# A megakernel's recurrence: the keys of the later half of the tokens made by GpSimd ahead of the loop, in place of ScalarE inside it

## The chip, the cores and the metric

One core of one Trainium2 chip runs the whole program in one launch. The time is the device time in microseconds (us), the median of several executions. The profile and its trace come from one further execution, whose own time and span stand in the table below.

## The reference

Two layers, each a gated cross-attention and a gated feed-forward block, over 16 sequences of 128 tokens with 256 features. The change lies in the first half of the second layer, a recurrence with 16 heads of 16 features (mLSTM), computed in its parallel form. Cut to that:

```python
ig = (x @ Wi + bi).transpose(0, 2, 1)[..., None]      # x: queries, keys and values side by side
fg = (x @ Wf + bf).transpose(0, 2, 1)[..., None]
log_f_cum = cumsum(log_sigmoid(fg))
log_D = tril(log_f_cum - log_f_cum^T) + ig^T
max_log_D = jnp.max(log_D, axis=-1, keepdims=True)
D = jnp.exp(log_D - max_log_D)
qk = jnp.einsum('bhsd,bhtd->bhst', qh, kh) / jnp.sqrt(jnp.asarray(dh, q.dtype))
C = qk * D
normalizer = jnp.maximum(jnp.abs(C.sum(-1, keepdims=True)), jnp.exp(-max_log_D))
h = jnp.einsum('bhst,bhtd->bhsd', C / (normalizer + EPS), vh)
hn = per-head layer norm of h, times ln_scale
x = x + jnp.tanh(g_xattn[1]) * hn
```

The queries are the normalised x; keys and values are both the context `ctx_2048`. Before it lies a softmax cross-attention and a mixture of 64 experts, behind it a causal attention and a mixture of 4 experts.

## The kernel before, in words

Every engine has its own instruction queue, worked off in the order in which the program wrote it; engines meet at semaphores that the code sets and waits on by hand. There is no planner: the order of the source is the order of the work. A batch is one sequence of 128 tokens, and `TOKENS` is 1024, half of all tokens, which is eight batches.

The recurrence has two stages. The **scan** (`scan_act`, `scan_dve`, `scan_pool`, `scan_pe`) makes what the loop needs. VectorE takes statistics of the last two chunks of four batches (line 1390), scales their rows (line 1402: a TENSOR_SCALAR with two values per row, eight of them, four to a chunk), fills three buffers of `log_peak` (line 1405), copies the values into `vaug` (line 1407) and clears a bank. TensorE turns the scaled rows into columns (line 1334), ScalarE copies these out (line 1359), and TensorE multiplies them with the gate weights (line 1317), once early for the chunks that are ready and once for the two that were scaled here. VectorE adds the context's share (line 1412), and a serial chain over VectorE and ScalarE gives the running sums and running maxima of the gates. TensorE runs eight products without use behind six steps of that chain (line 1343). GpSimd clears two tiles and lays out `log_gate` (lines 1444 to 1452) and has nothing more to do in the scan.

The **loop** (`cells_pe`, `cells_act`, `cells_dve`, `cells_pool`) runs over the 16 batches. For each batch TensorE makes the scores of keys and queries (line 1509) and the arguments of the decay (line 1499), ScalarE takes four exponentials (line 1581), VectorE multiplies scores and decay in four instructions (line 1647), TensorE weighs the values (line 1518) and turns the result back (line 1527), and ScalarE copies both out (lines 1593 and 1597). The scores of batch n wait for the four multiplications of batch n - 1. GpSimd scales finished groups of four batches from batch 6 on (lines 1707, 1666 to 1694) and adds them to the residual (line 1701); VectorE's statistics of the next block in batch 10 wait for the first of those sums.

The **keys** are the context's columns `ctxT` (features down the partitions, tokens across), once with the odd heads' features at zero and once with the even ones', at the scale 1/4: `parity` holds the factor of every partition, in two columns of one number each. `keys_act` (line 1300) makes them as ScalarE activations over 128x1024, eight in all: two halves of the tokens, two parities, two blocks of 128 features. Pieces 0 to 3, the earlier half, stand in the scan; pieces 4 to 7, the later half, stand at the end of batches 0 to 3 of the loop. TensorE waits for the first four in front of the loop and for all eight at batch 8. SP's loads of the next block, and VectorE's statistics for it, also wait for all eight, as those tiles lie where the context lay.

Other lines that are spoken of: 511 and 1023, row scalings as line 1402 in earlier stages; 665, 1155, 1701, 2458 and 1140, products or sums of two tiles on GpSimd; 1949 and 1951, steps of a root over eight numbers per row on VectorE.

Of the kernel before, what the change touches and what calls it, by code (L numbers as in the profile page):

```python
# [1214 lines left out]

def mlstm_semaphores(k):
    s = k.sems("m", "scale_in var root rows turned f_sums i_sums resets soft ln g neg e_sum e_rows token_sums e_token "
               "log_ready vaug keys gate_high gate_middle gate_rest gate_low peak_high peak_middle peak_rest peak_low "
               "arguments decayed scores product cleared weighted sums_copied turned_back cells squared larger summed rooted near nearest factors scaled scale_ready weighed_cells done")
    return s, [k.sem(f"m_peak_in{i}") for i in range(M_RING)], [k.sem(f"m_gates_in{i}") for i in range(NCHUNK)]  # L1220

# [73 lines left out]

def keys_act(k, m, s, piece):

    half, par, d = piece // 4, piece // 2 % 2, piece % 2
    cols = slice(half * TOKENS, (half + 1) * TOKENS)
    k.nc.scalar.activation(m.keys[:, par, d, cols], k.ctxT[:, d, cols], ACT.Identity, scale=k.parity[:, par:par + 1]).then_inc(s.keys)  # L1300


# [136 lines left out]
def scan_pool(k, m, w, s, before):  # L1439
    pool, own = k.nc.gpsimd, k.pool_steps  # L1440

    first = lambda t: t[:, :].rearrange("p (b t) -> p b t", t=P)[:, :, 0]
    pool.wait_ge(before.added, 2 * NCHUNK)
    pool.memset(w.keep[:, :], 1.0).then_inc(own.tick())
    pool.memset(w.drop[:, :], 0.0).then_inc(own.tick())
    pool.wait_ge(own.sem, own.n)
    pool.memset(first(w.keep), 0.0).then_inc(own.tick())
    pool.wait_ge(own.sem, own.n)
    pool.memset(first(w.drop), LOWEST).then_inc(s.resets)
    pool.tensor_copy(m.log_gate[:, :, :], k.key_rows[:, 0:P].unsqueeze(1).to_broadcast([P, NB, P])).then_inc(own.tick())  # L1450
    pool.wait_ge(own.sem, own.n)
    pool.memset(m.log_gate[0:PARTS, :, :], 1.0).then_inc(s.log_ready)


def cells_sp(k, m, w, s, peak_in, gates_in, finished, block):
# [31 lines left out]
def cells_pe(k, m, w, s, peak_in, gates_in, block):  # L1487
    pe, banks = k.nc.tensor, k.banks
    by_slot = lambda t, i: t.rearrange("p (d i e) s -> p i d (e s)", d=DK, i=SLOTS)[:, i]

    def argument(n, i):
        u = SLOTS * n + i
        out = banks[4 + u % 2]
        if u >= 2:
            pe.wait_ge(s.decayed, u - 1)
        if i == 0:
            pe.wait_ge(peak_in[n % M_RING], PARTS * DMA * (n // M_RING + 1))
            pe.wait_ge(gates_in[n // CHUNK], PARTS * DMA)
        pe.matmul(out[:, :].rearrange("p (d n) -> p d n", d=DK), m.log_gate[:, n, :], by_slot(m.log_peak[n % M_RING], i),
                  start=True, stop=True).then_inc(s.arguments)  # L1500

    def scores(n):
        if n:
            pe.wait_ge(s.product, SLOTS * n)
        for d in range(DK):
            for e in range(2):
                for i in range(SLOTS):
                    rows, cols = slice(32 * i, 32 * i + 32), slice(n * P, (n + 1) * P)
                    last = pe.matmul(banks[i][:, (2 * d + e) * P:(2 * d + e + 1) * P], m.keys[rows, e, d, cols], k.columns[rows, d, cols], start=True, stop=True)
        last.then_inc(s.scores)  # L1510

    def weigh(b):
        pe.wait_ge(s.product, SLOTS * (b + 1))
        if b:
            pe.wait_ge(s.sums_copied, b)
        for i in range(4):
            for tile in range(4):
                last = pe.matmul(banks[6][32 * tile:32 * tile + CD + 1, i * P:(i + 1) * P], m.vaug[:, b, 4 * i + tile, :], w.product[b % 2][:, 4 * i + tile, :],
                                 start=True, stop=True)
        last.then_inc(s.weighted)  # L1520

    def turn_back(b):
        pe.wait_ge(s.sums_copied, b + 1)
        if b:
            pe.wait_ge(s.cells, b)
        for i in range(4):
            last = pe.transpose(banks[7][:, i * P:(i + 1) * P], w.sums[b % 2][:, i * P:(i + 1) * P], k.ident[:, :])
        last.then_inc(s.turned_back)

    pe.wait_ge(s.keys, 4)  # L1530
    pe.wait_ge(s.vaug, 1)
    pe.wait_ge(s.cleared, 1)
    pe.wait_ge(k.constants, 1)
    for n in range(NB + 2):
        if n == 1:
            pe.wait_ge(s.e_rows, 1)
            for j in range(CHUNK):
                last = pe.transpose(banks[7][:, j * P:(j + 1) * P], m.e_rows[:, j * P:(j + 1) * P], k.ident[:, :])
            last.then_inc(s.token_sums)
        if n == 2:  # L1540
            pe.wait_ge(s.e_token, 1)
        if n == NB // 2:
            pe.wait_ge(s.keys, 8)
        if n < NB:
            if n == 0:
                scores(n)
            argument(n, 0)
            argument(n, 1)
            if n:
                scores(n)  # L1550
            argument(n, 2)
            argument(n, 3)
        if n in ROWS_TURNED:
            pe.wait_ge(s.cells, n - 2)
            block.turn_rows(ROWS_TURNED.index(n), banks[7])
        if 1 <= n <= NB:
            weigh(n - 1)
        if n in ROWS_TURNED:
            block.rows_copied(ROWS_TURNED.index(n))
        if n >= 2:  # L1560
            turn_back(n - 2)
# [9 lines left out]
def cells_act(k, m, w, s, block):  # L1571
    act, banks, own = k.nc.scalar, k.banks, k.act_steps

    for n in range(NB + 2):
        if n < NB:
            for i in range(SLOTS):
                u = SLOTS * n + i
                act.wait_ge(s.arguments, u + 1)
                if u >= M_DECAYS:
                    act.wait_ge(s.product, u - M_DECAYS + 1)  # L1580
                act.activation(w.decay[u % M_DECAYS][:, :, :].rearrange("p d n -> p (d n)"), banks[4 + u % 2][:, :], ACT.Exp).then_inc(s.decayed)
        if n == 1:
            act.wait_ge(s.token_sums, 1)
            by_token = banks[7][:, :].rearrange("p (j n h) -> p n j h", j=CHUNK, n=NCHUNK)[:, :, :, 0:CELLS]
            act.copy(m.e_token[:, :, :].rearrange("p (n j) h -> p n j h", n=NCHUNK), by_token).then_inc(s.e_token)
        if n in ROWS_TURNED:
            block.columns(ROWS_TURNED.index(n), banks[7])
        if 1 <= n <= NB:
            b = n - 1
            act.wait_ge(s.weighted, b + 1)  # L1590
            if b >= 2:
                act.wait_ge(s.turned_back, b - 1)
            act.copy(w.sums[b % 2][:, :], banks[6][:, :]).then_inc(s.sums_copied)
        if 2 <= n <= NB + 1:
            b = n - 2
            act.wait_ge(s.turned_back, b + 1)
            act.copy(m.cell[:, b, :, :], banks[7][:, :].rearrange("p (h d) -> p h d", h=CELLS)[:, :, 0:CD + 1]).then_inc(s.cells)
        if n < 4:
            keys_act(k, m, s, 4 + n)
        if n == ROWS_TURNED[-1]:  # L1600
            block.high_part()
        if n in SQUARED_AT:
            square_cells(k, m, s, SQUARED_AT.index(n))
# [251 lines left out]
class FirstInput:  # L1855
# [4 lines left out]

    def loads(self, cells):
        sp, m, s, io = self.k.nc.sync, self.m, self.s, self.k.io
        sp.wait_ge(cells.keys, 8)
        sp.wait_ge(cells.vaug, 1)
        sp.wait_ge(cells.g, 1)
        for dst, src in ((m.vectors[:, :], io["b_vectors"]), (m.head_bias[:, :, :], io["b_head_bias"]), (m.swap_bias[:, :, :], io["b_swap_bias"]),
                         (m.bo[:, :], io["b_bo"].broadcast_to([P, D]))):
            sp.dma_start(dst, src).then_inc(s.small_in, DMA)
        sp.dma_start(m.rope[:, :, :], io["b_rope"]).then_inc(s.tables_in, DMA)
        sp.dma_start(m.mask[:, :], io["b_mask"]).then_inc(s.tables_in, DMA)  # L1870
        for split, whole, landed in ((m.split_qk, self.k.qk_parts, self.ring["qk_in"]), (m.split_v, self.k.v_parts, self.ring["v_in"])):
            for i in range(2):
                sp.dma_start(split[i][:, :].bitcast(F32), whole[0, i]).then_inc(landed[0], DMA)

    def stats(self, cells):
        dve, s = self.k.nc.vector, self.s
        dve.wait_ge(cells.done, 1)
        dve.wait_ge(cells.keys, 8)
        two_norms_dve(self.k, self.m, s, self.k.resid[:, 0:CHUNK, :])

    def root(self):
# [930 lines left out]
```

## Time and profile before

| | |
|---|---|
| median of 3 executions | 1625.28 us (1619.21 to 1625.7) |
| the profiled execution's own time | 1626.83 us |
| its span in the trace | 1625.4 us |
| TensorE, matmul / weight load | 1548.8 us (95%) / 1252.1 us (77%) |
| VectorE | 1092.4 us (67%) |
| ScalarE | 983.4 us (61%) |
| GpSimd | 663.5 us (41%) |
| mean granted TensorE clock | 0.978 of full |

The shares are means over stages that differ much. The scan runs from about 893 to 920 us, the loop to about 994 us. In the rows, PE is TensorE, DVE is VectorE, ACT is ScalarE and POOL is GpSimd; L1402 is line 1402. A duration on an engine contains the time in which a started instruction is held up, so the same instruction can show two durations.

### The profile page before, as it was taken

To read this page: it belongs to the slowest core of one execution; us is meant where nothing else is said; L and a number is where in the kernel's file an instruction comes from. 1 tells how busy PE (TensorE), PEld (TensorE's weight loads), DVE (VectorE), ACT (ScalarE), POOL (GpSimd) and SP (SyncE) were. 2 spreads that over 40 slices of the span, in tenths; PEclk is the share of its full clock that TensorE was granted. 3 is DMA by queue.
4 is the path that set the end of the run, shared out by engine and by line. 5 is a ranking of instruction groups with operands and counts; after the bars stand their busy time and mean duration, and the time that the engine had idled before them with its cause. 6 is when DMAs were issued, how large, how long until landed. Compare 5 with 4: busy or idle time off the path is not lost.

```text
span 1625.4 us, 30345 instructions
## 1 busy us (share of the span) xinstructions
PE 1548.8 (95%) x10892; PEld 1252.1 (77%) x10892; DVE 1092.4 (67%) x2092; ACT 983.4 (61%) x2013; POOL 663.5 (41%) x595
## 2 busy tenths in 40 slices
PE   5799899889999999999999888899999999999999
PEld 3356565478888888888887356788888888888888
DVE  6788788478644446444444778978777868787665
ACT  4588788545433334433333677687787787787553
POOL 3343233133435533333333034677464457555100
PEclk8799999799999999999999999999999999999999
DMA  8877775354344433334440003434434444542320
GB/s 225 237 198 205 178 197 157 113 146 109 96 121 114 114 99 112 102 108 114 114 109 7 11 22 125 135 125 134 126 115 148 134 137 138 171 147 78 79 53 27
DMA packets 115782, 198.32 MB, mean 122 GB/s; under 512 B 17361, under 2 KB 64277, under 8 KB 112809
## 3 DMA queue, kind: packets, MB, share of 16 engines
q1 hardware_dynamic: 115394, 196.35, 42.5%
q8 instruction: 88, 1.44, 0.4%
q14 instruction: 60, 0.49, 0.1%
q10 hardware_dynamic: 240, 0.04, 0.0%
HBM read 167.64 MB, written 27.83 MB: 120 GB/s over the span
## 4 chain that ended last, share of the span: by engine, by line
PE 49%; issue 22%; POOL 14%; DVE 9%; ACT 4%; DMA 2%; POOLq 0%; SPq 0%; ACTq 0%; DVEq 0%
POOL e_hidden L1155 12%; PE bank L68 8%; PE bank L69 8%; PE bank L70 8%; PE bank L292 4%; PE bank L330 4%; PE bank L316 3%; PE bank L2242 3%; PE bank L2210 3%; PE bank L2232 1%; DMA a_qs<-a_mparts 1%; ACT b_turned L2316 1%; PE bank L340 1%; DVE m_product L1647 1%; DVE b_straight L2406 1%
## 5 line engine op out<-in xcount | busy, mean ns | idle before, releaser
L1155 POOL TENSOR_TENSOR e_hidden<-e_gated,e_comb_wide 128x512 f32<-128x512 f32 x132 | 211.0, 1599 | 338.2 <-DVE e_gated L1120 322.5
L994 ACT CAST e_hidden_hi<-e_hidden 128x512 fp32r<-128x512 f32 x132 | 82.0, 621 | 316.8 <-POOL e_hidden L1155 316.8
L1111 DVE TENSOR_TENSOR e_hidden_lo<-e_hidden,e_hidden_hi 128x512 fp32r<-128x512 f32 x132 | 99.2, 751 | 213.6 <-ACT e_hidden_hi L994 213.6
L70 PE MATMUL bank<-e_x_hi,e_weights_lo 128*128 128x512 f32 x520 | 206.2, 397 | 0.0
L68 PE MATMUL bank<-e_x_hi,e_weights_hi 128*128 128x512 f32 x520 | 205.1, 394 | 0.7 <-ACT e_comb_rows L952 0.7
L69 PE MATMUL bank<-e_x_lo,e_weights_hi 128*128 128x512 f32 x520 | 205.2, 395 | 0.0
L2316 ACT ACTIVATE b_turned<-bank,b_swap_bias 64x512 f32<-64x512 f32 x256 | 174.9, 683 | 31.3 <-PE bank L70 27.0
L555 DVE TENSOR_REDUCE a_negmax<-bank 128x2 f32<-128x512 f32 x256 | 165.1, 683 | 39.1 <-PE bank L292 38.3
L450 ACT ACTIVATE a_exp<-bank 128x512 f32<-128x512 f32 x256 | 143.9, 596 | 23.6 <-PE bank L316 15.0
L2458 POOL TENSOR_TENSOR b_turned<-b_turned,b_rope_q 128x512 f32<-128x512 f32 x64 | 83.3, 1301 | 173.5 <-ACT b_turned L2316 173.5
L68 PE MATMUL bank<-e_weights_hi,e_hidden_hi 128*128 128x256 f32 (+1 forms) x528 | 147.8, 280 | 3.1 <-DVE e_hidden_lo L1111 3.0
L70 PE MATMUL bank<-e_weights_hi,e_hidden_lo 128*128 128x256 f32 (+1 forms) x528 | 149.0, 282 | 0.0
L69 PE MATMUL bank<-e_weights_lo,e_hidden_hi 128*128 128x256 f32 (+1 forms) x528 | 148.0, 280 | 0.0
L1120 DVE TENSOR_TENSOR e_gated<-e_silu,bank 128x512 f32<-128x512 f32 x132 | 90.5, 686 | 51.6 <-PE bank L70 40.2
L70 PEld LDWEIGHTS bank<-e_x_hi,e_weights_lo 128*128 128x128 f32 x520 | 98.0, 188 | 21.6
L68 PEld LDWEIGHTS bank<-e_x_hi,e_weights_hi 128*128 128x128 f32 x520 | 98.4, 189 | 18.7 <-ACT e_comb_rows L952 0.9
L292 PE MATMUL bank<-a_ks,a_qs 72*128 72x256 bf16 x512 | 104.0, 287 | 8.5 <-DVE a_negmax L555 6.5
L69 PEld LDWEIGHTS bank<-e_x_lo,e_weights_hi 128*128 128x128 f32 x520 | 98.0, 188 | 17.9
L2305 ACT ACTIVATE b_probs<-b_probs,b_peak 128x128 f32<-128x128 f32 x256 | 99.3, 392 | 16.1 <-DVE b_peak L2390 16.0
L68 PEld LDWEIGHTS bank<-e_weights_hi,e_hidden_hi 128*128 128x128 f32 (+1 forms) x528 | 99.1, 188 | 9.7 <-DVE e_hidden_lo L1111 3.9
L316 PE MATMUL bank<-a_qs,a_ks 75*128 75x256 bf16 x512 | 99.3, 278 | 7.6 <-DMA a_qs<-a_mparts 6.7
L2406 DVE TENSOR_TENSOR b_straight<-b_straight,b_turned 128x512 f32<-128x512 f32 x128 | 105.2, 861 | 0.0
(356 smaller groups left out, 4052.7 us busy)
## 6 DMA issues: line engine op xcount, KB each, us to landing
e_comb_wide<-e_combT SPq DMA_DIRECT2D x130, 256.0 KB, 4.2
e_raw<-in_e_weights SPq DMA_DIRECT2D x64, 384.0 KB, 4.7
b_qk_hi<-b_qk_parts SPq DMA_DIRECT2D x64, 256.0 KB, 2.7
b_qk_lo<-b_qk_parts SPq DMA_DIRECT2D x64, 256.0 KB, 3.0
a_qs<-a_q_parts SPq DMA_DIRECT2D x48, 192.0 KB
a_ks<-a_k_units SPq DMA_DIRECT2D x48, 192.0 KB
b_qk_parts<-columns SPq DMA_DIRECT2D x32, 256.0 KB, 5.0
b_vw_hi<-b_v_parts SPq DMA_DIRECT2D x16, 512.0 KB, 4.0
```

What stands on the lines that cost most here:

```text
L68: pe.matmul(out, w_hi, x_hi, start=start, stop=False, skip_group_check=True)
L69: pe.matmul(out, w_hi, x_lo, start=False, stop=False, skip_group_check=True)
L70: return pe.matmul(out, w_lo, x_hi, start=False, stop=stop, skip_group_check=True)
L292: last = pe.matmul(bank[:, qb * POS:(qb + 1) * POS], m.qs[r][0:TERM_ROWS, h, qb * P:(qb + 1) * P], m.ks[r][0:TERM_ROWS, h, :], start=True, ...
L316: last = pe.matmul(bank[:, kb * POS:(kb + 1) * POS], m.ks[r][0:ROWS, h, kb * P:(kb + 1) * P], m.qs[r][0:ROWS, h, :], start=True, stop=True)
L450: act.activation(m.expo[at % A_EXPS][:, :, :].rearrange("p k q -> p (k q)"), banks[2 + h % 2][:, :], ACT.Exp, scale=float(1 / np.sqrt(np.f ...
L555: dve.tensor_reduce(m.negmax[b % 2][:, h, :], banks[h % 2][:, :].rearrange("p (q n) -> p q n", q=2), AX.X, ALU.max, negate=True).then_inc( ...
L1111: dve.tensor_tensor(lo[rows, :], m.hidden[at % 2][rows, :], hi[rows, :].bitcast(F32), ALU.subtract).then_inc(s.hidden_lo)
L1155: pool.tensor_tensor(m.hidden[i][rows, :], m.gated[i][rows, :], m.comb_wide[u % E_RING][rows, chunk * BANK:(chunk + 1) * BANK], ALU.mult). ...
L2305: last = act.activation(w.probs[n % 3][:, b, :], w.probs[n % 3][:, b, :], ACT.Exp, bias=w.peak[i][:, b:b + 1], accum_out=w.total[i][:, b:b ...
L2316: last = act.activation(w.turned[i][dst:dst + half, which, :], banks[bank][src:src + half, :], ACT.Identity, bias=m.swap_bias[dst:dst + ha ...
L2406: dve.tensor_tensor(w.straight[n % 2][:, which, :], w.straight[n % 2][:, which, :], w.turned[n % 2][:, which, :], ALU.add).then_inc(s.rotated)
```

## The change

The later half of the keys leaves ScalarE's part of the loop. Behind the last instruction of `scan_pool`, GpSimd makes it in four TENSOR_TENSOR products of `ctxT` with the parity column, repeated 1024 times, over 128x1024. They count on a semaphore of their own, `late_keys`. TensorE waits for that one at batch 8; the two other places that waited for eight keys now wait for four of each kind. The first half stays as it was.

```diff
 def keys_act(k, m, s, piece):
-    half, par, d = piece // 4, piece // 2 % 2, piece % 2
-    cols = slice(half * TOKENS, (half + 1) * TOKENS)
+    par, d, cols = piece // 2, piece % 2, slice(0, TOKENS)
     k.nc.scalar.activation(m.keys[:, par, d, cols], k.ctxT[:, d, cols], ACT.Identity, scale=k.parity[:, par:par + 1]).then_inc(s.keys)
...
     pool.memset(m.log_gate[0:PARTS, :, :], 1.0).then_inc(s.log_ready)
+    late = slice(TOKENS, 2 * TOKENS)
+    pool.wait_ge(k.parity_ready, 2)
+    for par in range(2):
+        for d in range(DK):
+            pool.tensor_tensor(m.keys[:, par, d, late], k.ctxT[:, d, late], k.parity[:, par:par + 1].to_broadcast([P, TOKENS]), ALU.mult).then_inc(s.late_keys)
...
         if n == NB // 2:
-            pe.wait_ge(s.keys, 8)
+            pe.wait_ge(s.late_keys, 2 * DK)
...
-        if n < 4:
-            keys_act(k, m, s, 4 + n)
...
-        sp.wait_ge(cells.keys, 8)
+        sp.wait_ge(cells.keys, 4)
+        sp.wait_ge(cells.late_keys, 2 * DK)
...
-        dve.wait_ge(cells.keys, 8)
+        dve.wait_ge(cells.keys, 4)
+        dve.wait_ge(cells.late_keys, 2 * DK)
```

## Rows read from the trace of the kernel before

**Rows 1.** The page: busy time by engine, and the chain by engine.

```profile
PE 1548.8 (95%) x10892; PEld 1252.1 (77%) x10892; DVE 1092.4 (67%) x2092; ACT 983.4 (61%) x2013; POOL 663.5 (41%) x595
...
PE 49%; issue 22%; POOL 14%; DVE 9%; ACT 4%; DMA 2%; POOLq 0%; SPq 0%; ACTq 0%; DVEq 0%
```

**Rows 2.** Chain of waits in order of time: start us, us, engine, tile, line.

```profile
896.29 1.32 DVE m_norm_stats L1390 x4
...
898.33 1.38 DVE m_norm_rows L1402 x4
...
901.21 1.81 DVE m_log_peak L1405 x3
...
903.47 2.12 DVE m_vaug L1407
...
906.18 0.59 DVE m_fg L1412
...
912.93 7.08 PE bank L1343 x32
```

**Rows 3.** Timeline of ScalarE: start us, us, engine, line, operation, count [idle before].

```profile
932.44 1.15 ACT L1300 ACTIVATE m_keys<-context_T,context_parity 128x1024 f32<-128x1024 f32 x1
933.49 2.15 ACT L1581 ACTIVATE m_decay<-bank 128x512 f32<-128x512 f32 x4
```

**Rows 4.** Timeline of VectorE in the loop, batches 0, 5 and 6.

```profile
922.17 2.48 DVE L1647 TENSOR_TENSOR m_product<-bank,m_decay 128x512 f32<-128x512 f32 x4 [4.41 <-ACT m_decay L1581]
...
942.67 2.48 DVE L1647 TENSOR_TENSOR m_product<-bank,m_decay 128x512 f32<-128x512 f32 x4 [1.50 <-PE bank L1509]
946.45 2.48 DVE L1647 TENSOR_TENSOR m_product<-bank,m_decay 128x512 f32<-128x512 f32 x4 [1.30 <-PE bank L1509]
```

**Rows 5.** Timeline of TensorE in the loop, scores of batch 5.

```profile
941.43 1.17 PE L1509 MATMUL bank<-columns,m_keys 32*128 32x128 f32 x32
```

**Rows 6.** Timeline of GpSimd, scan and loop.

```profile
894.38 1.89 POOL L1450 COPY m_log_gate<-context_key_rows 128x2048 bf16<-128x2048 bf16 x1
896.32 1.79 POOL L1452 MEMSET m_log_gate<- 3x2048 bf16 x1
950.33 2.19 POOL L1707 TENSOR_TENSOR m_cell<-m_cell,m_ln_scale 128x1024 f32<-128x1024 f32 x1 [52.21 <-ACT m_square L1568]
...
963.71 1.94 POOL L1694 TENSOR_TENSOR m_cell<-m_cell,m_root 128x1024 f32<-128x1024 f32 x1
```

**Rows 7.** Timeline of VectorE in the scan.

```profile
894.84 1.45 DVE L1395 TENSOR_SCALAR m_norm_rstd<-m_norm_mean_var 128x4 f32<-128x4 f32 x1
```

**Rows 8.** Timelines of GpSimd and VectorE, at 401 us.

```profile
401.34 1.29 POOL L1155 TENSOR_TENSOR e_hidden<-e_gated,e_comb_wide 128x512 f32<-128x512 f32 x1 [3.36 <-DVE e_gated L1120]
...
401.38 1.39 DVE L1023 TENSOR_SCALAR e_norm_rows<-resid,e_norm_mean_var,e_norm_rstd 128x256 f32<-128x256 f32 x1
```

**Rows 9.** Timelines of GpSimd and VectorE, at 1048 us.

```profile
1048.04 1.30 POOL L2458 TENSOR_TENSOR b_turned<-b_turned,b_rope_q 128x512 f32<-128x512 f32 x1
1049.27 1.32 POOL L2458 TENSOR_TENSOR b_turned<-b_turned,b_rope 128x512 f32<-128x512 f32 x1
...
1048.16 1.20 DVE L1949 TENSOR_TENSOR b_root_step<-b_root_step,b_first_rstd 128x8 f32<-128x8 f32 x1
1049.40 1.22 DVE L1951 SCALAR_TENSOR_TENSOR b_root<-b_root_step,b_root 128x8 f32<-128x8 f32 x1
```

**Rows 10.** Busy time by stretch: us, engines' busy us (count), granted clock, DMA.

```profile
891.00:898.00 7.00, 5.50 (x16) 1.31 (x16) 6.44 (x20) 3.67 (x4) 4.76 (x6) 0.51 0.08 21
...
969.00:973.00 4.00, 0.57 (x10) 0.29 (x12) 3.86 (x15) 1.47 (x3) 1.95 (x10) 1.00 0.15 29
973.00:976.00 3.00, 3.00 (x46) 1.84 (x46) 2.71 (x5) 0.93 (x2) 2.75 (x4) 0.52 0.86 278
```

**Rows 11.** Timeline of TensorE in the scan.

```profile
893.00 6.09 PE L1317 MATMUL bank<-columns,context_gate_w 128*32 128x512 f32 x16 [1.50 <-DVE resid L1128]
...
904.02 3.63 PE L1317 MATMUL bank<-columns,context_gate_w 128*32 128x512 f32 x16 [0.77 <-ACT columns L1359]
```

More of the change, by code:

```diff
@@ L1217, in mlstm_semaphores @@
     s = k.sems("m", "scale_in var root rows turned f_sums i_sums resets soft ln g neg e_sum e_rows token_sums e_token "
-               "log_ready vaug keys gate_high gate_middle gate_rest gate_low peak_high peak_middle peak_rest peak_low "
+               "log_ready vaug keys late_keys gate_high gate_middle gate_rest gate_low peak_high peak_middle peak_rest peak_low "
                "arguments decayed scores product cleared weighted sums_copied turned_back cells squared larger summed rooted near nearest factors scaled scale_ready weighed_cells done")
```

## The prediction

> **What bounds the kernel now.** I read the page first: its busy times, then its shares of the chain of waits [rows 1]. TensorE is busy for 95% of the span, yet holds only 49% of the chain; the rest is hand-overs between engines, so a change is worth what it moves in its own stage. Two stages are touched: the scan in front of the loop (892 to 920 us) and the loop over 16 batches (920 to 994 us).
>
> Next I read the chain in order of time for the scan [rows 2]. From 896.29 to 906.77 us it is one nearly unbroken run of VectorE: statistics, the eight row scalings of line 1402, three copies of line 1405, the large copy of line 1407, a clear, then line 1412. Whatever holds VectorE here is paid in full. From 912.93 us the chain is 32 products of line 1343 on TensorE.
>
> Then the loop. ScalarE's rows show the removed work, activations of 1.15 us, of which the later four lie in batches 0 to 3, each right ahead of the next batch's exponentials [rows 3]. In VectorE's rows of line 1647, one row per batch, two neighbouring batches without keys start 3.78 us apart [rows 4]. That is a closed ring: four multiplications (2.48 us), then the scores of the next batch on TensorE (1.17 us) [rows 4, 5] and 0.13 us of hand-over.
>
> Last, GpSimd: its scan work ends at 896.32 + 1.79 = 898.11 us, and it next does something at 950.33 us, after 52.2 us of idling [rows 6].
>
> **The change part by part.** *Removed from ScalarE.* Batch 0 starts its multiplications at 922.17 us, batch 5 at 942.67 us: 20.50 us for five batches [rows 4]. At the ring's 3.78 us they take 18.90 us. The excess, 1.60 us, is what the four activations cost, 4.6 us of work, of which the rest lay in ScalarE's waits. Next late is the ring itself. Later batches wait for each other and for GpSimd's work on their own results, so they shift by the same amount. Gain: 1.6 us; bounds 0 (something else late by chance) and 1.6.
>
> *Added on GpSimd.* Four TENSOR_TENSORs over 128x1024 float32, with one input a column repeated 1024 times. Line 1694, the same size with a repeated input, takes 1.94 us; line 1707, whose second input is not repeated within a row, 2.19 us [rows 6]. From the other side, a copy of 2048 columns with one input takes 1.89 us [rows 6], so 0.95 us for 1024 if the repeated column costs nothing. I take 1.94 us, nearest in form. GpSimd's own queue has cover for this: behind the four stands line 1707 at 950.33 us, 52 us later. If that cover were gone, the 7.8 us would stand on the path of the cells.
>
> *Where they run.* GpSimd leaves 0.05 us between its operations there (894.38 + 1.89 to 896.32), so the first starts at about 898.17 us; the column it reads was ready long before. VectorE's first row scaling was issued at 898.33 us [rows 2]. The two engines hold each other up. The TENSOR_SCALAR of line 1395, four numbers per row, took 1.45 us at 894.84 us, and ended 0.02 us after GpSimd's copy that began at 894.38 us [rows 6, 7]. More to the point, line 1023 is the same operation in the same shape as line 1402 (128x256, two values per row): beside a GpSimd TENSOR_TENSOR from 401.34 to 402.63 us it took 1.39 us and ended 0.14 us after it [rows 8]; line 1402 undisturbed advances by 1.38 / 4 = 0.35 us. And when GpSimd has several operations queued, one VectorE operation gets through behind each: at 1048.04 and 1049.27 us GpSimd ran two in a row, and two VectorE operations of eight numbers per row took 1.20 and 1.22 us, one ending with each; GpSimd's spacing, 1.23 us, did not suffer [rows 9].
>
> So in the changed kernel the four scalings of the first chunk should end behind the four key operations one by one. The last key operation ends at 898.17 + 4 x 1.94 = 905.93 us, the fourth scaling 0.14 us later at 906.07, where it ended at 898.33 + 1.38 = 899.71 us. Loss: 6.4 us, on the chain. Bounds: with 2.19 us each 7.4; with 0.95 us each 2.4; no holding at all 0.
>
> At this place a rule of the Trainium skill says otherwise in part. "SBUF — State Buffer", section "Who interferes with whom", lets a VectorE instruction with at most one SBUF input, outside the 2-port modes, run beside GpSimd freely. Line 1402 moves 256 columns in 0.35 us, line 1407 4096 in 2.12 us, so by its pace line 1402 is such an instruction; the held line 1023 speaks against the rule here. What it would make of the time is rival 2.
>
> *TensorE behind it.* Its first products end at 893.00 + 6.09 = 899.09 us; the transposes that follow wait for these rows, so it idles from there to 906.1 us. Between 969 and 973 us, where TensorE was busy for 0.57 of 4 us, the granted clock was still full, and in the next 3 us, with TensorE busy throughout, it was 0.52, the 1.2 GHz level [rows 10]. The 16 products of line 1317 took 6.09 us from 893 us on and 3.63 us from 904.02 us on [rows 11]; the granted clock from 891 to 898 us was 0.51 [rows 10]. The first half of the 16 frees line 1412. In the kernel before, that path ended at 904.02 + 3.63 / 2 = 905.8 us, against 906.18 us at which VectorE took line 1412 up, so 0.4 us is covered. At the half clock the half costs (6.09 - 3.63) / 2 = 1.2 us more, and the transposes ahead of it something too. Bounds 0 and 2.5 (the whole difference); I take 1.0.
>
> *Waits and queues.* No transfer is moved. SP's first loads and VectorE's statistics in batch 10 get one wait more, for keys that are done at 906 us. TensorE's wait in batch 8 (946.45 + 2 x 3.78, some 954 us) has the scores and everything after behind it, with 48 us to spare. ScalarE loses four instructions and gains no wait. All this at nothing.
>
> *Sum.* -1.6 + 6.4 + 1.0 = +5.8 us. On the profiled execution's 1626.83 us this is 1632.6 us. That execution stood 1.55 us above the median of 1625.28 us, so the median of the changed kernel should be 1631.1 us; I say 1631. Its own range: 2.19 us per key operation and 2.5 us for the clock give +8.3, no clock loss gives +4.8, and some 2 us either way for the runs' own scatter (1619.21 to 1625.7) make it 1628 to 1635.5.
>
> **The rivals.**
> 1. *No collision: faster.* The key operations find gaps, or the repeated column does not use what the engines share. Then only the loop's 1.6 us are left: 1623.7 us. It decides if line 1402 keeps its 0.35 us beside GpSimd. For it: the four statistics of line 1390 from 896.29 us on took no more than 1.32 us beside GpSimd's memset of line 1452 [rows 2, 6]. Against it: rows 8 and 9.
> 2. *The scalings run free, the copies pay.* Line 1402 ends at 901.21 us as before; the key operations run at 898.17, 900.11, 902.05 and 903.99 us, and each of the three copies from 901.21 us on ends behind one: the last at 906.07 instead of 903.02 us. Loss 3.05, gain 1.6: 1626.7 us. TensorE's path is then not delayed. This is what the rule of "SBUF — State Buffer" gives. Against it: rows 8.
> 3. *The repeated column is nearly free.* 0.95 us per operation: 2.4 - 1.6 = +0.8 us, no clock loss: 1626.1 us. For it only the one-input copy; against it line 1694.
> 4. *The clock stays low.* The idle 7 us leave TensorE at half the clock through the products of line 1317 (+2.5 us) and on into the 32 of line 1343 on the chain, 7.08 us [rows 2], which at the ratio 6.09 / 3.63 grow by 4.8 us: 6.4 + 2.5 + 4.8 - 1.6 = +12.1, 1637.4 us. Against it: after the busy stretch from 893 us on, the second 16 products took 3.63 us [rows 11].
>
> **How the numbers follow.** Forecast 0.66, rival 1 0.08, rival 2 0.06, rival 3 0.08, rival 4 0.12. The range 1623.5 to 1636.5 us holds the forecast, rivals 1 to 3 and the lower edge of rival 4; what is left out is most of rival 4 and the scatter around rival 1. About 0.5%, 8.1 us, is what can be told from no change here, so slower by more needs over 1633.4 us: most of rival 4 (0.11) and the upper fifth of the forecast (0.14), 0.25. Faster by over 0.5% lies beyond any mechanism here and is left to scatter: 0.03. Within: 0.72.
>
> **What would show it.** In the changed trace: four GpSimd rows writing the keys from about 898.2 us with 1.9 us each; the four scalings of the first chunk at about 2 us each; line 1405 starting near 907.6 instead of 901.2 us; TensorE's 16 later products longer than 3.63 us, with a granted clock under 1 somewhere from 904 to 912 us; line 1647 at 3.8 us per batch for batches 0 to 5, without the 4.5 us ones. I am wrong if the scalings keep 0.4 us each beside GpSimd, if VectorE gets all of its queue through behind the first key operation, or if the loop's batches stay as far apart without the activations.

## The result

The changed kernel takes 1629.2 us (median of 11 executions, 1625.27 to 1634.64) where the kernel before took 1625.11 us in the same comparison. The ratio is 1.0034 (1.0020 to 1.0049), that is 5.5 us (3.3 to 8.0) slower; it is taken from the means of the executions (1623.6 and 1629.2 us), while the medians are 4.1 us apart. The profiled execution has a span of 1628.4 us, 3.0 us longer than that of before.

From the page of the changed kernel, busy time by engine (compare [rows 1]): ScalarE has lost 4.6 us, GpSimd has gained 6.9 us, and VectorE 9.0 us, though VectorE was given no instruction. That is the first sign of where the time went.

```profile
PE 1549.5 (95%) x10892; PEld 1252.9 (77%) x10892; DVE 1101.4 (68%) x2092; ACT 978.8 (60%) x2009; POOL 670.4 (41%) x599
```

The timeline of GpSimd in the changed kernel (columns as in [rows 6]) shows its first memset of the scan, the one that ended its scan work before, and right behind that the four key operations, merged into one row: 7.43 us for four, starts 1.85 us apart.

```profile
887.61 0.53 POOL L1443 MEMSET m_keep<- 128x512 f32 x1 [4.61 <-DVE resid L1128]
...
890.93 1.79 POOL L1451 MEMSET m_log_gate<- 3x2048 bf16 x1
892.69 7.43 POOL L1456 TENSOR_TENSOR m_keys<-context_T,context_parity 128x1024 f32<-128x1024 f32 x4
```

The timeline of VectorE beside it (compare [rows 2, 4, 7]):

```profile
892.65 7.51 DVE L1394 TENSOR_SCALAR m_norm_rstd<-m_norm_mean_var 128x4 f32<-128x4 f32 x1
...
900.27 1.38 DVE L1401 TENSOR_SCALAR m_norm_rows<-resid,m_norm_mean_var,m_norm_rstd 128x256 f32<-128x256 f32 x4
...
903.07 1.89 DVE L1404 COPY m_log_peak<-context_log_first 128x2048 bf16<-128x2048 bf16 x3
...
910.55 0.69 DVE L1411 TENSOR_TENSOR m_fg<-bank,context_gate_parts 128x512 f32<-128x512 f32 x1 [2.42 <-PE bank L1316]
...
926.65 2.48 DVE L1649 TENSOR_TENSOR m_product<-bank,m_decay 128x512 f32<-128x512 f32 x4 [4.41 <-ACT m_decay L1585]
```

GpSimd's first memset of the scan and the same 128x4 operation in the kernel before:

```profile
893.01 0.53 POOL L1444 MEMSET m_keep<- 128x512 f32 x1 [4.70 <-DVE resid L1128]
```

```profile
898.04 0.17 DVE L1395 TENSOR_SCALAR m_norm_rstd<-m_norm_mean_var 128x4 f32<-128x4 f32 x1
```

The reader is to see four things. The operation over 128x4 that adds a constant, that of the second chunk (line 1394 here, 1395 before), is issued at 892.65 us, 0.04 us ahead of the first key operation, and takes 7.51 us: it ends at 900.16 us, with the last key operation (892.69 + 7.43 = 900.12). In the kernel before it came just as late in GpSimd's memset (0.07 us before the end of it) but with nothing behind that, and took 0.17 us. The four row scalings behind it run at their old pace, 1.38 us for four. At 910.55 us line 1411 (1412 before) has waited 2.42 us for TensorE, where it waited for nothing [rows 2]. And the loop starts at 926.65 us. Batch 5 follows 18.90 us later, where it took 20.50 us [rows 4]:

```profile
945.55 2.48 DVE L1649 TENSOR_TENSOR m_product<-bank,m_decay 128x512 f32<-128x512 f32 x4 [1.29 <-PE bank L1513]
```

TensorE between (compare [rows 11]): 7.53 us of idling for the first scaled rows, transposes and then the 16 later gate products in 5.47 us instead of 3.63:

```profile
887.61 6.57 PE L1316 MATMUL bank<-columns,context_gate_w 128*32 128x512 f32 x16 [1.50 <-DVE resid L1128]
901.71 1.11 PE L1333 MATMUL bank<-ident,m_norm_rows 128*128 128x128 f32 x4 [7.53 <-DVE m_norm_rows L1401]
...
906.88 5.47 PE L1316 MATMUL bank<-columns,context_gate_w 128*32 128x512 f32 x16 [0.77 <-ACT columns L1358]
```

The stretches of the changed kernel (columns as in [rows 10]; the granted clock is the third number from the end) put these products at about half the clock, the 1.2 GHz level, and the warming products (line 1342 here, 1343 before) behind them at the full one:

```profile
898.00:904.00 6.00, 1.90 (x8) 1.51 (x9) 5.93 (x13) 0.79 (x2) 2.13 (x2) 0.50 0.00 0
904.00:911.00 7.00, 6.23 (x22) 2.67 (x22) 4.29 (x6) 3.04 (x4) 0.00 (x0) 0.53 0.00 0
911.00:920.00 9.00, 7.68 (x36) 2.74 (x32) 6.74 (x10) 6.44 (x8) 0.00 (x0) 1.00 0.00 0
```

The span alone would mislead. In this execution the scan began at 887.61 us (GpSimd's first memset), in that of before at 893.01 us, and the change touches nothing ahead of it: that part differs by 5.4 us between these two executions. So the stage has to be read from its own start. From that memset to the first multiplication of batch 0 and of batch 5 it is 29.2 and 49.7 us before (922.17 and 942.67 against 893.01), 39.0 and 57.9 us after (926.65 and 945.55 against 887.61). That is 9.9 us lost and 1.6 us won back, 8.3 us in all in this execution.

### The profile page after: what moved, and what is told of

Read it like the earlier page. It is cut to its first block, busy times and chain, and to the rows that moved or that the text cites. A ratio compares the mean times of both kernels' runs of the same rounds, so it can differ in the third digit from the quotient of the medians.

```text
span 1628.4 us, 30346 instructions
## 1 busy us (share of the span) xinstructions
PE 1549.5 (95%) x10892; PEld 1252.9 (77%) x10892; DVE 1101.4 (68%) x2092; ACT 978.8 (60%) x2009; POOL 670.4 (41%) x599
## 4 chain that ended last, share of the span: by engine, by line
PE 48%; issue 22%; POOL 14%; DVE 9%; ACT 4%; DMA 3%; POOLq 0%; SPq 0%; ACTq 0%; DVEq 0%
POOL e_hidden L1155 12%; PE bank L68 8%; PE bank L69 8%; PE bank L70 8%; PE bank L292 4%; PE bank L330 3%; PE bank L316 3%; PE bank L2246 3%; PE bank L2214 3%; DMA a_qs<-a_mparts 2%; PE bank L2236 1%; DVE m_product L1649 1%; ACT b_turned L2320 1%; PE bank L1513 1%; PE bank L340 1%
## 5 line engine op out<-in xcount | busy, mean ns | idle before, releaser
L68 PE MATMUL bank<-b_x_hi,b_qk_hi 128*128 128x512 f32 x256 | 101.6, 397 | 3.7 <-DVE b_straight L2378 3.6
```

Of the source, the lines that this page charges most:

```text
L68: pe.matmul(out, w_hi, x_hi, start=start, stop=False, skip_group_check=True)
```

## The experiments

The two distances, worked out in the same way from each trace, and the hold of the 128x4 operation and the time of the 16 later gate products, in us. Only e1, e7 and e11 were timed in several executions. Of the others there is one execution each, and only the stage is read: their scans begin anywhere from 888.5 to 895.2 us, behind work that no edit touches.

| kernel | to batch 0 | to batch 5 | 128x4 operation | 16 gate products |
|---|---|---|---|---|
| before | 29.2 | 49.7 | 0.17 | 3.63 |
| with the change | 39.0 | 57.9 | 7.51 | 5.47 |
| e1, keys behind the scan | 29.2 | 48.1 | 0.17 | 3.63 |
| e2, waits between the keys | 38.3 | 57.2 | 1.96 | 5.74 |
| e3, keys behind the 128x4 operation | 37.9 | 56.8 | 0.17 | 6.09 |
| e4, two keys of four in the scan | 35.3 | 54.2 | 3.81 | 5.43 |
| e5, TENSOR_SCALAR on GpSimd | 37.1 | 56.0 | 0.17 | 3.63 |
| e6, 28 products without use | 38.8 | 57.7 | 7.51 | 5.47 |
| e7, ScalarE in the scan | 29.2 | 48.3 | 0.17 | 3.63 |
| e8, a value per row for the 128x4 operation | 37.3 | 56.2 | 7.51 | 3.63 |
| e9, keys behind the row scalings | 31.7 | 50.6 | 0.17 | 3.63 |
| e10, 36 + 8 products without use | 36.8 | 55.7 | 7.51 | 3.63 |
| e11, the change again | 39.0 | 57.9 | 7.51 | 5.29 |
| e12, keys already under way | 37.6 | 56.5 | 1.61 | 3.63 |

**e1: the same work, placed behind the scan.**

```diff
 def scan_pool(k, m, w, s, before):
-    (the four key operations)
 def cells_pool(k, m, w, s, block):
     k.nc.gpsimd.wait_ge(s.scale_ready, 1)
+    (the four key operations)
```

> The four key operations moved behind the scan's last VectorE instruction (GpSimd waits for it first). Measured from GpSimd's first memset of the scan to batch 0's and batch 5's first multiplication: 29.2 and 49.7 us before, 39.0 and 57.9 us with the change. Theory (the whole loss is GpSimd holding VectorE inside the scan): 29.2 and 48.1 us, the key operations run beside the first multiplications, which read a bank and one SBUF tile and keep 2.48 us for four, and the time is 1.6 us under the kernel before. Rival (any GpSimd operation with two inputs holds the multiplications too): 29.2 and up to 3 us more to batch 5, 51 us.

Timelines of VectorE and GpSimd in this kernel:

```profile
895.59 0.17 DVE L1394 TENSOR_SCALAR m_norm_rstd<-m_norm_mean_var 128x4 f32<-128x4 f32 x1
...
895.88 1.38 DVE L1401 TENSOR_SCALAR m_norm_rows<-resid,m_norm_mean_var,m_norm_rstd 128x256 f32<-128x256 f32 x4
...
919.72 2.48 DVE L1644 TENSOR_TENSOR m_product<-bank,m_decay 128x512 f32<-128x512 f32 x4 [4.41 <-ACT m_decay L1580]
923.50 2.48 DVE L1644 TENSOR_TENSOR m_product<-bank,m_decay 128x512 f32<-128x512 f32 x4 [1.29 <-PE bank L1508]
```

```profile
915.40 7.45 POOL L1714 TENSOR_TENSOR m_keys<-context_T,context_parity 128x1024 f32<-128x1024 f32 x4 [19.73 <-DVE m_ln_scale L1435]
```

The scan is as before the change, and the multiplications keep 2.48 us for four and 3.78 us from batch to batch, although the last key operations (to 922.85 us) run beside the first of them. So the multiplications are not held, and the whole loss of the change lies in the scan. The time is 1621.93 us against 1623.48 us; the ratio 0.9991 (0.9974 to 1.0007) holds the 1.6 us but does not tell it from none.

**e7: no GpSimd at all, two activations moved into a gap of ScalarE in the scan** (an edit of the kernel before).

```diff
+    for piece in range(6, 8):
+        keys_act(k, m, s, piece)
     act.wait_ge(s.soft, 1)
...
-    pe.wait_ge(s.keys, 4)
+    pe.wait_ge(s.keys, 6)
...
-        if n < 4:
+        if n < 2:
             keys_act(k, m, s, 4 + n)
```

> All keys on ScalarE again as before the change, but two of the four late activations stand in the scan behind the column copies, where ScalarE idled 2.4 us, and only batches 0 and 1 keep one each. Theory (only the activations in batches 2 and 3 delayed the loop, those in 0 and 1 were covered): 29.2 us to batch 0 and 48.1 us to batch 5. Rival (all four cost alike, 0.4 us each): 29.2 and 48.9 us; if the two in the scan come too late for the exponential, up to 1 us more to batch 0.

Timeline of VectorE, batches 0, 2, 3 and 5:

```profile
920.45 2.48 DVE L1649 TENSOR_TENSOR m_product<-bank,m_decay 128x512 f32<-128x512 f32 x4 [4.41 <-ACT m_decay L1583]
...
928.01 2.48 DVE L1649 TENSOR_TENSOR m_product<-bank,m_decay 128x512 f32<-128x512 f32 x4 [1.30 <-PE bank L1511]
932.00 2.48 DVE L1649 TENSOR_TENSOR m_product<-bank,m_decay 128x512 f32<-128x512 f32 x4 [1.50 <-PE bank L1511]
...
939.56 2.48 DVE L1649 TENSOR_TENSOR m_product<-bank,m_decay 128x512 f32<-128x512 f32 x4 [1.30 <-PE bank L1511]
```

Batch 0 comes as early as before, batch 5 after 19.11 us instead of 20.50. Before, the first batches started 3.78, 3.79, 4.47, 4.47 and 3.99 us apart; here only the one from batch 2 to batch 3, behind the second activation, still takes 3.99 us. So the activations in batches 2 and 3 cost nearly all of the 1.6 us. Ratio 0.9987 (0.9969 to 1.0005): as e1, within its interval not told from the kernel before. The intervals of both lie below that of the change.

**e2: a wait between the key operations.**

```diff
             pool.tensor_tensor(m.keys[:, par, d, late], ...).then_inc(s.late_keys)
+            pool.wait_ge(s.late_keys, par * DK + d + 1)
```

> The kernel with the change, with GpSimd waiting for each key operation's end before it issues the next. Theory (VectorE's held operation needs a moment in which GpSimd has nothing in flight, and four operations issued without a wait overlap by 0.03 us and leave none): the 128x4 operation that was held for 7.5 us is released behind the first key operation after 1.9 us, and the next three VectorE operations of that kind are each held by one more; to batch 0 again 39 us, as the sum of the holds is the same. Rival (VectorE loses every time while GpSimd has an operation queued): 7.5 us for the one operation again.

```profile
893.56 1.96 DVE L1394 TENSOR_SCALAR m_norm_rstd<-m_norm_mean_var 128x4 f32<-128x4 f32 x1
...
895.64 6.24 DVE L1401 TENSOR_SCALAR m_norm_rows<-resid,m_norm_mean_var,m_norm_rstd 128x256 f32<-128x256 f32 x4
```

With a gap in GpSimd's queue (timeline of VectorE above) the 128x4 operation is through after one key operation, 1.96 us, and three of the four scalings are then held in turn: 6.24 us where four take 1.38. The sum nearly stays, 38.3 us to batch 0 where 39 was expected.

**e3: the keys started behind the 128x4 operation**, so that they meet the scalings.

```diff
     pool.wait_ge(k.parity_ready, 2)
+    pool.wait_ge(s.var, len(LEFT))
```

> The kernel with the change, but GpSimd starts the four key operations only once the second chunk's 128x4 operation (the one that was held for 7.5 us) is through, so that they meet the 128x256 row scalings, as the prediction had it. Theory A (what is held for all four is the kind of operation: one input without a value per row; scalings, with values per row, get through one behind each key operation): four scalings of about 1.9 us each. Theory B (whatever VectorE operation meets four GpSimd operations without waits is held for all of them): one scaling of about 7.4 us, the others 0.41. To batch 0 about 38 to 39 us in both.

Timeline of VectorE, one scaling of it by itself, and GpSimd:

```profile
895.76 0.17 DVE L1394 TENSOR_SCALAR m_norm_rstd<-m_norm_mean_var 128x4 f32<-128x4 f32 x1
...
896.04 6.17 DVE L1401 TENSOR_SCALAR m_norm_rows<-resid,m_norm_mean_var,m_norm_rstd 128x256 f32<-128x256 f32 x4
```

```profile
898.34 1.98 DVE L1401 TENSOR_SCALAR m_norm_rows<-resid,m_norm_mean_var,m_norm_rstd 128x256 f32<-128x256 f32 x1
```

```profile
896.38 7.59 POOL L1457 TENSOR_TENSOR m_keys<-context_T,context_parity 128x1024 f32<-128x1024 f32 x4 [0.54 <-DVE m_norm_rstd L1394]
```

There is no wait between the four key operations here either, and yet the scalings get through one by one: the first before the keys start, the next three behind one key operation each (1.98 us for the one shown), and the first of the next chunk behind the fourth. This is what the prediction had in mind. Theory A was left standing by this run: for the change itself the kind of operation would decide. e8 puts that to the test. By the Trainium skill, "SBUF — State Buffer", section "Who interferes with whom", an instruction with one SBUF input outside the 2-port modes would not be held; the scalings advance at 0.33 us per 256 columns when undisturbed (1.38 for four) and are held for 1.98 us each here, so, as far as that pace tells that they run outside those modes, the measurement speaks against it for an operation with two values per row.

**e8: the 128x4 operation with a value per row.** It multiplies by a 1.0 from a tile in addition.

```diff
-        dve.tensor_scalar(t.rstd[:, :], t.mean_var[:, :, 1], EPS_LN, None, ALU.add).then_inc(s.var)
+        dve.wait_ge(s.resets, 1)
+        dve.tensor_scalar(t.rstd[:, :], t.mean_var[:, :, 1], EPS_LN, w.keep[:, 1:2], ALU.add, ALU.mult).then_inc(s.var)
```

> The kernel with the change, with the VectorE operation that was held for 7.5 us (128x4, plus a constant) given a value per row as well, a 1.0 by which it multiplies; its size stays. Theory A (the kind decides: with a value per row an operation gets through behind the first key operation): held 1.9 us, and the next three scalings one by one about 2 us each; to batch 0 38.4 us. Rival (its size decides, or that it comes first): 7.5 us again, scalings at 0.41.

```profile
896.37 7.51 DVE L1395 TENSOR_SCALAR m_norm_rstd<-m_norm_mean_var,m_keep 128x4 f32<-128x4 f32 x1
```

The timeline of VectorE shows 7.51 us again: theory A fell. The timeline of TensorE and the stretches of this kernel show something more. The hold and the idling are those of the change, and yet the gate products run at the full clock:

```profile
910.61 3.63 PE L1316 MATMUL bank<-columns,context_gate_w 128*32 128x512 f32 x16 [0.77 <-ACT columns L1358]
```

```profile
904.00:910.00 6.00, 4.02 (x16) 3.00 (x16) 5.78 (x14) 2.00 (x5) 0.00 (x0) 0.50 0.00 0
910.00:915.00 5.00, 4.39 (x20) 1.44 (x21) 3.82 (x5) 2.72 (x4) 0.00 (x0) 1.00 0.00 0
```

To batch 0 this execution took 37.3 us instead of 39.0. The same cause, 7.3 us of hold (7.51 - 0.17), is thus followed by 2.5 us of further loss in one execution (39.04 - 29.16 - 7.34) and by 0.8 in another (37.33 - 29.16 - 7.34).

**e9: the keys behind the row scalings**, so that they meet the copies.

```diff
     pool.wait_ge(k.parity_ready, 2)
+    pool.wait_ge(s.rows, len(LEFT))
```

> The kernel with the change, with the four key operations started behind the second chunk's row scalings, so that they meet the three bf16 copies of 128x2048, which have one input and no value per row. Theory A (that kind is held until GpSimd's four are all through): one copy of about 7 to 8 us, the others 0.69. Rival (only the small operation was held so long): each copy held by one key operation, about 2 us each. The transposes and the later gate products then come as early as before the change, at full clock (3.63 us for the 16). To batch 0 36 us by the theory, 34 to 35 us by the rival, plus what the clock loses ahead of the warming products.

Timelines of VectorE and GpSimd:

```profile
901.01 1.89 DVE L1404 COPY m_log_peak<-context_log_first 128x2048 bf16<-128x2048 bf16 x3
...
903.21 3.59 DVE L1406 COPY m_vaug<-ctx 128x4096 f32<-128x4096 f32 x1
...
908.01 1.09 DVE L1413 SCALAR_TENSOR_TENSOR m_scratch<-m_fg 128x512 f32<-128x512 f32 x1
...
911.73 1.51 DVE L1417 SCALAR_TENSOR_TENSOR m_scratch<-m_fg,m_scratch 128x512 f32<-128x512 f32 x1 [2.04 <-ACT m_scratch L1363]
```

```profile
901.54 11.16 POOL L1457 TENSOR_TENSOR m_keys<-context_T,context_parity 128x1024 f32<-128x1024 f32 x4 [3.54 <-DVE m_norm_rows L1401]
```

Both expectations of the holds missed; the gate products came at 3.63 us as expected. VectorE's first copy was under way when GpSimd came, and the three copies kept their 1.89 us: it was GpSimd that waited, 11.16 us for its four instead of 7.43. Its first key operation, from 901.54 us, took 3.11 us where 1.88 is its time, about as long as the rest of the three copies (to 902.90 us) and itself one behind the other. Only the large copy (3.59 instead of 2.27), line 1413 (1.09 instead of 0.69) and line 1417 (1.51 instead of 0.69) were held. To batch 0 it costs 2.6 us, a quarter of what the change does.

**e12: the keys already under way when the 128x4 operation comes.** The memset goes behind them.

```diff
-    pool.wait_ge(own.sem, own.n)
-    pool.memset(m.log_gate[0:PARTS, :, :], 1.0).then_inc(s.log_ready)
     pool.wait_ge(k.parity_ready, 2)
+    pool.wait_ge(k.dve_steps.sem, k.stats_made)     (taken behind VectorE's statistics of the chunk)
     (the four key operations)
+    pool.wait_ge(own.sem, own.n)
+    pool.memset(m.log_gate[0:PARTS, :, :], 1.0).then_inc(s.log_ready)
```

> The kernel with the change, with GpSimd's memset of log_gate moved behind the four key operations, and these started when the second chunk's statistics are made, some 0.4 us before the 128x4 operation: it now meets a key operation under way, with GpSimd idle before, instead of a memset with the key operations queued behind. Theory (that operation, for what it is, stays held until GpSimd has nothing left): held until the fourth key operation ends, 7 us. Rival (what held it so long was the memset under way, which only writes, with the keys behind it): held 1.5 us by the first key operation, and the next three scalings 2 us each. To batch 0 37 to 39 us in both, as the sum of the holds is nearly the same.

Timelines of VectorE and GpSimd:

```profile
895.40 1.61 DVE L1395 TENSOR_SCALAR m_norm_rstd<-m_norm_mean_var 128x4 f32<-128x4 f32 x1
...
897.13 7.54 DVE L1402 TENSOR_SCALAR m_norm_rows<-resid,m_norm_mean_var,m_norm_rstd 128x256 f32<-128x256 f32 x4
```

```profile
895.10 7.54 POOL L1456 TENSOR_TENSOR m_keys<-context_T,context_parity 128x1024 f32<-128x1024 f32 x4 [1.48 <-DVE m_norm_stats L1389]
902.58 1.94 POOL L1458 MEMSET m_log_gate<- 3x2048 bf16 x1
```

The rival's times came. The same operation, of the same kind, is held 1.61 us by the first key operation, which had started 0.30 us ahead of it, and the four scalings are held in turn, 7.54 us: three behind one key operation each, and the fourth, issued at 902.70 us, behind the memset that now follows them (it ends at 904.67 us, the memset at 904.52). What makes the 7.51 us is therefore not the operation itself but how it meets GpSimd: in the change it is issued while the memset is still running, 0.04 us ahead of the first key operation, and the keys follow without a wait between. With a wait between the keys (e2) it is released after one, and with another kind of key operation behind the same memset (e5 below) it is not held at all. Whether the memset under way or the order of the two issues decides was not told apart, as every run with one has the other, and why all four go first stays open.

**e4: two of the four in the scan, two behind it.**

```diff
-    for par in range(2):
+    for par in range(1):
         for d in range(DK):   (the other parity goes behind scale_ready, as in e1)
```

> Two of the four key operations stay in the scan, two stand behind its last VectorE instruction. Theory (the hold is as long as the key operations that run back to back): the 128x4 operation is held 3.8 us instead of 7.5; TensorE idles some 4 us instead of 7.5, so its clock costs between 0 and 2.5 us; to batch 0 29.2 + 3.7 + (0 to 2.5) = 32.9 to 35.4 us. Rival (a hold is a fixed price, paid once): 39 us again.

```profile
896.11 3.81 DVE L1394 TENSOR_SCALAR m_norm_rstd<-m_norm_mean_var 128x4 f32<-128x4 f32 x1
```

The hold follows the number of key operations: 3.81 us for two, 7.51 for four (timeline of VectorE). The way to batch 0 is at the upper edge of the expectation, as TensorE's clock was low behind this shorter idling of 4.0 us as well (5.43 us for the gate products).

**e5: TENSOR_SCALAR with a value per row on GpSimd.**

```diff
-            pool.tensor_tensor(..., k.parity[:, par:par + 1].to_broadcast([P, TOKENS]), ALU.mult)
+            pool.tensor_scalar(..., k.parity[:, par:par + 1], None, ALU.mult)
```

> The kernel with the change, the four key operations as TENSOR_SCALAR with the parity as a value per row in place of TENSOR_TENSOR with a repeated column. Theory (two inputs set GpSimd's pace): half the time, about 0.95 us each, held 3.8 us, to batch 0 33 to 35.4 us. Rival (GpSimd's pace is set per element of its output, as line 1694's 1.94 us for 1024): 1.9 us each and 39 us again.

Timelines of GpSimd and VectorE:

```profile
898.57 1.79 POOL L1451 MEMSET m_log_gate<- 3x2048 bf16 x1
900.36 11.64 POOL L1456 TENSOR_SCALAR m_keys<-context_T,context_parity 128x1024 f32<-128x1024 f32 x4
```

```profile
900.28 0.17 DVE L1394 TENSOR_SCALAR m_norm_rstd<-m_norm_mean_var 128x4 f32<-128x4 f32 x1
...
900.57 5.62 DVE L1401 TENSOR_SCALAR m_norm_rows<-resid,m_norm_mean_var,m_norm_rstd 128x256 f32<-128x256 f32 x4
...
906.31 4.19 DVE L1401 TENSOR_SCALAR m_norm_rows<-resid,m_norm_mean_var,m_norm_rstd 128x256 f32<-128x256 f32 x4
```

Neither pace came: 11.64 us for four, 2.9 us each, half as slow again as with the repeated column. The 128x4 operation was issued 0.08 us before the memset's end, as in the change, with four GpSimd operations behind that memset and no wait, and yet it went through in 0.17 us. The scalings were held instead, 5.62 and 4.19 us for four each where 1.38 is their time. So the 7.51 us need more than a memset with operations queued behind it: here, where these are TENSOR_SCALARs, the 128x4 operation loses nothing at the same meeting.

**e6 and e10: TensorE kept at work while it waits.** e6 puts 28 products without use behind the first gate products; e10 puts 36 there and two behind each of the four groups of transposes.

```diff
     gates(COLUMNS_AT, False)
+    (two waits for the constants)
+    for _ in range(28):          (e10: 36)
+        pe.matmul(banks[7], k.ident_16, k.mask_16 repeated, start=True, stop=True)
...
             last.then_inc(s.turned)
+            for _ in range(2):   (e10 only)
+                (the same product)
```

> The kernel with the change, with 28 products without use (128x512 bf16, as line 1343 of the kernel before) put on TensorE behind its first gate products, where it idled 7.5 us. Theory (2.5 us of the loss are the halved clock of the transposes and the later gate products): the clock stays full, the 16 later gate products take 3.63 us instead of 5.47, and batch 0 is reached after 36.5 instead of 39.0 us. Rival (these products are slower for another reason, or wait for something else): 39.0 us again, at 5.5 us for the 16.

Timeline of TensorE and stretches, e6:

```profile
900.54 6.22 PE L1329 MATMUL bank<-context_mask,context_ident 128*128 128x512 bf16 x28
908.27 0.66 PE L1338 MATMUL bank<-ident,m_norm_rows 128*128 128x128 f32 x4 [1.52 <-DVE m_norm_rows L1406]
...
913.18 5.47 PE L1317 MATMUL bank<-columns,context_gate_w 128*32 128x512 f32 x16 [0.77 <-ACT columns L1363]
```

```profile
909.00:917.00 8.00, 6.46 (x22) 3.07 (x24) 5.56 (x10) 3.60 (x5) 0.00 (x0) 0.57 0.00 0
```

The 28 ran out 1.5 us before the rows came. The transposes began at the full clock, but the stretch from 909 us on has 0.57, and the gate products took 5.47 us. (The clock did not fall right when the 28 ran out, at 906.8 us, as the next expectation has it: it was 1.00 until 910 us, behind the first transposes.) The cause was not yet told apart.

> The kernel with the change, with 36 products without use ahead of the transposes and two more behind each group of them: 28 ran out 1.7 us before the rows came, and the clock fell right then. Theory (the clock is the whole of the 2.4 us): the clock stays full until batch 0, the 16 later gate products take 3.63 us and batch 0 is reached after 36.6 us, up to 0.5 us more where a product without use stands in the way. Rival (the products are slower for another reason): 5.5 us and 39.0 us again.

The same views, e10:

```profile
898.50 7.94 PE L1328 MATMUL bank<-context_mask,context_ident 128*128 128x512 bf16 x36
...
910.99 3.63 PE L1316 MATMUL bank<-columns,context_gate_w 128*32 128x512 f32 x16 [0.34 <-ACT columns L1364]
```

```profile
898.00:908.00 10.00, 9.59 (x48) 4.21 (x45) 9.93 (x12) 0.79 (x2) 6.74 (x4) 1.00 0.00 0
908.00:915.00 7.00, 6.66 (x37) 2.98 (x37) 6.19 (x9) 3.66 (x5) 0.00 (x0) 1.00 0.00 0
```

With the clock at 1.00 throughout, the 16 take 3.63 us and batch 0 comes after 36.8 us, 2.2 us earlier at the same hold of 7.51 us. So the clock accounts for that part: in every kernel of the table the 16 take 3.63 us where the granted clock over them is 1.00, and 5.29 to 6.09 us where it is 0.58 to 0.68. That the products without use kept it up is not shown by one execution, as e8 came to 3.63 us without them.

**e11: the change again**, unedited, with its own comparison.

> The kernel with the change once more, as it is, to set its time against its stage. The trace puts the recurrence 8.2 us behind (39.0 instead of 29.2 us to batch 0, 1.6 us back by batch 5), but eleven runs gave a ratio of 1.0034 (1.0020 to 1.0049), 5.5 us. Theory (the stage costs about 8 us in every execution, and the eleven runs scattered): 1.0050. Rival (the clock's share, 2.4 us, is lost in some executions only): 1.0035 to 1.0045, with a stage of 36.6 or 39.0 us.

The ratio is 1.0041 (1.0025 to 1.0056), 6.6 us (4.1 to 9.1); the stage in its profile is 39.0 us, as in the first. (The medians are 7.5 us apart.) The number is the rival's, but the interval holds the theory's too. e5, e8 and e12 ran the gate products at the full clock, the change did not in either of its profiles; how often it would is left open. By the stage, an execution of the change costs between 6.6 us (7.34 + 0.83 - 1.60, at e8's clock) and 8.3 us. The intervals of both comparisons reach into that range; the 5.5 us of the first lie below it.

## Why the prediction was right, and where it was not

The outcome forecast was 1631 us with the change slower by 5.8 us; measured were 1629.2 us and 5.5 us (3.3 to 8.0), later 6.6 us (4.1 to 9.1). The direction and the mechanism, GpSimd holding VectorE on the chain, hold: e1 takes the holding away and leaves the gain. That the numbers lie within 0.3 us of each other is in part luck, as the interval is over 4 us wide and the stage in the profile shows 8.3 us. Step by step:

1. *The gain of 1.6 us in the loop* was right: 18.90 us for five batches, and every batch at the ring's 3.78 us. It was also carried on in full: the distances from batch 5 to the end are alike (682.7 us before, 682.9 us with the change).
2. *The key operations at 1.94 us* were a little slow: 1.85 us from start to start.
3. *"One VectorE operation gets through behind each"* failed for the change. The prediction let the key operations meet the first chunk's scalings at 898.33 us of the trace of before, and passed over the 128x4 operation of the second chunk, issued 0.29 us ahead of them and during GpSimd's memset. That one was held by all four key operations. So the sign it named, four scalings at about 2 us each, did not come: they ran at 0.35 us each, after the keys. The rule drawn from [rows 9] is right in e3 and e12, and wrong in the change, and in e9, where GpSimd's first key operation waited for three copies. For the time it made little difference, as the sum of the holds is what counts: 7.3 us instead of 6.4, because the 128x4 operation hides only its own 0.17 us under the keys, where four scalings would have hidden 1.38.
4. *The clock term of 1.0 us* was mis-sized: 2.5 us in the profiled execution, at the bound given (2.5), and 0.8 us in e8. Both profiles of the change have the larger loss; whether e8's edit or the execution makes the difference is open.
5. *Queues and waits at nothing* was right: batch 8 waits for nothing, and GpSimd's next work is not late.
6. *The rivals.* No collision (1) and free scalings (2) fell by the rows above: the scalings are held in e2, e3 and e12. The cheap repeated column (3) fell by 1.85 us per operation. The clock staying low into the warming products (4) did not happen: the 32 on the chain took 7.08 us as before.

The sum in the profiled execution is thus 7.3 + 2.5 - 1.6 = 8.2 us against 5.8 us, two terms too small; the means of the timed executions lie nearer to the forecast than that one.

## What to carry to other kernels

An idle engine is not a free place: before work is moved to GpSimd, look at what VectorE does in the same stretch and whether that is on the chain. Here the same four operations cost 8 to 10 us in front of the loop and nothing 20 us later, beside multiplications that read a bank and one tile. And when the changed stage is small against the scatter between executions, read it from its own start in the trace, not from the span.

## What the runs showed of the hardware that was not expected

- A VectorE operation issued 0.07 us before the end of a GpSimd memset, with four GpSimd TENSOR_TENSORs behind that without a wait, waited for all four: 7.51 us, and 3.81 us for two. With a wait between them it waited 1.96 us, meeting the first of them already under way 1.61 us, and with four TENSOR_SCALARs in their place it took 0.17 us. It works the other way round too: in e9 a GpSimd operation waited for three VectorE copies in a row. The Trainium skill, "SBUF — State Buffer", section "Summary: rules for kernel authors", says that where VectorE is in a 2-port mode, or has two inputs in SBUF while GpSimd reads there, the second to issue is blocked until the first finishes. e12, where VectorE came second, and e9, where GpSimd did, show such a blocking; the 7.51 us, behind four operations that VectorE was issued ahead of, go beyond it.
- GpSimd's TENSOR_SCALAR with a value per row took 2.9 us for 128x1024, its TENSOR_TENSOR with that value as a repeated column 1.9 us.
- While TensorE was idle for 7.5 to 8 us (the change twice, e8, e12), the granted clock fell to a half: in the change it was 0.93 from 893 to 897 us and 0.50 from 897 to 901 us. Whether it was back for the later gate products differed between executions with the same hold (5.47 us in the change, 3.63 in e8).
